# A decoder kernel's rotary attention: the norm applied behind the rotation, and a new merge of the instruction walks

**Trace summary.** The page is one execution under the profiler, slowest core; times in us unless marked ns, Lnnn a source line. Parts: engine busy times, 40 slices in busy tenths (PEclk is TensorE's granted clock), DMA queues, the critical chain, the costliest instruction groups (busy, mean ns, idle before and its releaser), DMA issues.

```text
span 2119.7 us, 39922 instructions
## 1 busy us (share of the span) xinstructions
PE 1751.5 (83%) x14536; PEld 1353.4 (64%) x14536; DVE 1447.3 (68%) x4894; ACT 1043.7 (49%) x2588; POOL 459.4 (22%) x448
## 2 busy tenths in 40 slices
PE   6688999999999477878999788899968866865886
PEld 5455677767766355556887577666648855643775
DVE  6678624776877588688888767766774456667743
ACT  3267534666665456656333354455434445631433
POOL 3300010000001100000556300000265454313442
PEclk9899999999999699889999899999988988985899
DMA  5234067000000888876200423323116544332456
GB/s 176 62 90 115 21 218 245 1 1 1 1 1 28 239 220 241 234 208 199 80 1 8 107 63 88 88 66 87 43 46 193 152 126 100 92 95 79 133 184 187
DMA packets 210603, 228.95 MB, mean 108 GB/s; under 512 B 15508, under 2 KB 178732, under 8 KB 209768
## 3 DMA queue, kind: packets, MB, share of 16 engines
q1 hardware_dynamic: 205416, 216.10, 35.9%
q0 software_dynamic: 4992, 10.30, 1.4%
HBM read 130.96 MB, written 94.98 MB: 107 GB/s over the span
## 4 chain that ended last, share of the span: by engine, by line
PE 43%; DVE 27%; DMA 12%; POOL 7%; ACT 5%; issue 4%; SPq 2%; DVEq 0%; POOLq 0%; ACTq 0%
PE banks L699 38%; DMA skew<-region 3%; PE banks L1014 3%; ACT P L1465 2%; DVE P L1791 2%; DVE region L1871 2%; POOL route L2609 2%; SPq L2633 2%; DMA back<-mask,block_to 2%; POOL sorted L2521 2%; DVE region L1791 2%; DMA stacks<-region 2%; DVE negm L1802 2%; DVE route L1791 1%; DMA P<-skew 1%
## 5 line engine op out<-in xcount | busy, mean ns | idle before, releaser
L2457 POOL TENSOR_TENSOR norms<-norms,consts 128x2 f32<-128x2 f32 x112 | 80.5, 719 | 1258.6 <-DVE norms L1795 1258.2
L1465 ACT ACTIVATE P<-P,negm 128x256 f32<-128x256 f32 x512 | 240.6, 498 | 134.2 <-DVE negm L2043 78.1
L1465 ACT ACTIVATE P<-banks 128x512 f32<-128x512 f32 (+2 forms) x392 | 187.1, 510 | 143.5 <-PE banks L699 140.1
L1802 DVE TENSOR_REDUCE negm<-banks 128x2 f32<-128x512 f32 (+1 forms) x264 | 149.1, 590 | 42.0 <-PE banks L699 38.6
L699 PE MATMUL banks<-kz,qs 128*128 128x256 bf16 (+1 forms) x512 | 123.6, 277 | 44.5 <-DMA kz<-stacks 17.9
L1465 ACT ACTIVATE region<-banks 128x384 f32<-128x384 f32 (+4 forms) x221 | 109.6, 504 | 91.1 <-PE banks L699 62.8
L699 PE MATMUL banks<-xnT,region 128*128 128x256 f32 x544 | 140.4, 393 | 4.0 <-ACT xnT L1465 3.9
L699 PE MATMUL banks<-bands,identb 128*128 128x160 bf16 (+1 forms) x768 | 140.4, 246 | 0.0
L699 PE MATMUL banks<-region 64*128 64x256 f32 (+6 forms) x922 | 128.9, 368 | 13.7 <-ACT region L1465 8.8
L699 PE MATMUL banks<-qs,kz 128*128 128x256 bf16 (+2 forms) x512 | 114.1, 266 | 17.3 <-ACT P L1465 10.9
L699 PE MATMUL banks<-qv,region 128*128 128x256 bf16 (+2 forms) x512 | 115.0, 266 | 13.9 <-ACT P L1465 9.2
(11 more groups left out here) (288 smaller groups left out, 4471.8 us busy)
## 6 DMA issues: line engine op xcount, KB each, us to landing
stacks<-region SPq DMA_DIRECT2D x178, 192.0 KB, 3.0
sorted<-qs SPq DMA_DIRECT2D x4, 4160.0 KB
skew<-region SPq DMA_DIRECT2D x64, 256.0 KB, 4.1
qs<-stacks SPq DMA_DIRECT2D x24, 408.0 KB
kz<-stacks SPq DMA_DIRECT2D x48, 192.0 KB
skew<-region SPq DMA_DIRECT2D x64, 128.0 KB, 3.3
skew_room<-skew SPq DMA_DIRECT2D x32, 256.0 KB, 3.9
P<-skew SPq DMA_DIRECT2D x32, 256.0 KB, 3.9
```

The source lines that it names most:

```text
L1465: return a.e.activation(o, i, f, **kw)
L1802: return v.e.tensor_reduce(o, a, AX, op, negate=negate)
L2457: g.e.tensor_tensor(room[:, :, 0], room[:, :, 0], pows[:, :], ALU.pow).then_inc(done, 1)
```

**Old kernel.**

| What | Before |
|---|---|
| Time, median of 3 runs | 2114.87 us (2108.61 to 2123.14) |
| Span of the profiled execution | 2119.7 us |
| PE matmul busy | 1751.5 us (83%) |
| DVE busy | 1447.3 us (68%) |
| ACT busy | 1043.7 us (49%) |
| POOL busy | 459.4 us (22%) |
| Chain that ended last, by engine | PE 43%, DVE 27%, DMA 12%, POOL 7%, ACT 5%, issue 4% |
| DMA traffic | 228.95 MB, 108 GB/s |

**Task.**

```python
    def _L3_attn_ref(x, Wq, Wkv, Wproj):   # x is normed: 8 x 256 x 128
        ...
        H, KV = (N_HEAD, N_KV_HEAD)        # 16, 4
        d = C // H                         # 8
        ...
        q = q / (jnp.linalg.norm(q, axis=-1, keepdims=True) + EPS)
        k = k / (jnp.linalg.norm(k, axis=-1, keepdims=True) + EPS)
        cos, sin = _rope_tables(T, d)
        cos = cos[None, None]
        sin = sin[None, None]
        q = q * cos + _rotate_half(q) * sin
        k = k * cos + _rotate_half(k) * sin
        k = jnp.repeat(k, n_rep, axis=1)
        v = jnp.repeat(v, n_rep, axis=1)
        ...                                # causal mask with a window of 64
        scores = jnp.einsum('bhqd,bhkd->bhqk', q, k) * scale
        scores = jnp.where(mask[None, None], scores, -jnp.inf)
        attn = jax.nn.softmax(scores, axis=-1)
        y = jnp.einsum('bhqk,bhkd->bhqd', attn, v)
        y = y.transpose(0, 2, 1, 3).reshape(B, T, C)
        return y @ Wproj.T
```

**Patch.** The products with the sine and cosine tables and their sum are made on the values that are not yet divided by their norms, in the stage in which POOL takes the root. They, like the last product, take both token blocks in one instruction each. The values of v are copied behind the sum of squares instead of ahead of it. Behind the root, DVE inverts it as before, multiplies k by it in place, and multiplies q by it while writing it to its reordered place. `v.next(s.var)` only counts, and adds no instruction. All five strings of `TURNS` are new, with more and shorter turns: the table takes 132 lines of the file with what surrounds it instead of 83. The first two lines of three of them are shown.

```diff
@@ -50,83 +50,132 @@
 TURNS = {
-    "tensor": ("11110200210011001200210013001500610021002200210013001500610021002200210013001500710023002100130013003001200200"
-        "21002200200201020040101001210013003110330012003200320011003300330013002100520041003010041030100100100123001200"
...
+    "tensor": ("0200120031110100320013001400410022002100320023001400510011002100210011001100130014002100210031001100210011001500"
+        "1001210020021021002102120110220011002101110020103100301002001200110011001100210011001100110021001100110011001300"
...
-    "vector": ("22110011001200210013003004004100130144134030010013014010040200204100130144020010400100300100120030020023001200"
-        "41010202106311001066010010301034003200470050100300302032133100331002010010660100103011460237002040330030206203"
...
+    "vector": ("0002101010110211011100100210100111002100100100110010010101100100130140011100101100101010011012012010010012001100"
+        "2001201001010110110102001300410020120011010020200100100200100110100300201001001100100103011010104110020010100100"
...
-    "gpsimd": ("19117001001100117011001200210011002100110011d0400d010014001100110011001100110011001100110022001010108001010100"
-        "10010012100300120050011100100100100110170060011100100100100100140011001200e001012003100d0300110011001100110011"
...
+    "gpsimd": ("130101010100140030201001101010012010201110011001001100110010102100110011b010101010100210080103140011001100110012"
+        "0021001100110022001010107001110100100100111004002100210010012100100100100100111002001300210030011100100100100100"
...
 }
...
@@ -1826,6 +1875,7 @@
                 i = v.e.bn_aggr(s.mv[:, t, :], s.stats[:, t, :])
             step(i)
             ts(s.rstd[:, :, :], s.mv[:, :, 1:2], 1e-5, None, ALU.add).then_inc(s.var, 1)
+            v.next(s.var)
             if (s.n, j) == (0, 0):
                 yield
                 cut_row()
@@ -2356,37 +2407,33 @@
             yield
             v.wait_ge(s.f_out, out_before(j) + 2)
             v.wait_ge(consts_sem, V_ONES[s.n])
-            for t in range(TOK):
-                i = v.e.tensor_copy(vv[:, t, :, :, 0:DH], qkv[:, t, n_qk:n_qk + KV, :].unsqueeze(2).to_broadcast([128, G, 4, DH]))
             flat = s.route[:, :, :, :].rearrange("p a t e -> p (a t e)")
             norm2 = flat[:, 0:TOK * n_qk].rearrange("p (t h) -> p t h", t=TOK)
             half = flat[:, 64:64 + TOK * n_qk].rearrange("p (t h) -> p t h", t=TOK)
+            rp = P["rope"].rearrange("p (a t d) -> p a t d", a=2, t=TOK)
+            hd = DH // 2
             step(tt(sq, raw, raw, ALU.mult))
             red(norm2, sq, ALU.add).then_inc(s.var, 1)
+            for t in range(TOK):
+                v.e.tensor_copy(vv[:, t, :, :, 0:DH], qkv[:, t, n_qk:n_qk + KV, :].unsqueeze(2).to_broadcast([128, G, 4, DH]))
+            v.wait_ge(s.var, v.next(s.var))
+            for o in range(2):
+                at, other = slice(o * hd, (o + 1) * hd), slice((1 - o) * hd, (2 - o) * hd)
+                i = tt(sq[:, :, :, at], raw[:, :, :, other], rp[:, 1, :, at].unsqueeze(2).to_broadcast([128, TOK, n_qk, hd]), ALU.mult)
+            step(i)
+            step(tt(raw, raw, rp[:, 0, :, :].unsqueeze(2).to_broadcast([128, TOK, n_qk, DH]), ALU.mult))
+            step(tt(raw, raw, sq, ALU.add))
             yield
             v.wait_ge(s.rstd_ready, v.next(s.rstd_ready))
             step(ts(half, half, 1e-6, None, ALU.add))
             step(v.e.reciprocal(half, half))
             step(ts(half[:, :, 0:H], half[:, :, 0:H], DH ** -0.5, None, ALU.mult))
-            step(tt(raw, raw, half.unsqueeze(3).to_broadcast([128, TOK, n_qk, DH]), ALU.mult))
-            rp = P["rope"].rearrange("p (a t d) -> p a t d", a=2, t=TOK)
-            hd = DH // 2
-            for t in range(TOK):
-                for o in range(2):
-                    i = tt(sq[:, t, :, o * hd:(o + 1) * hd], raw[:, t, :, (1 - o) * hd:(2 - o) * hd],
-                           rp[:, 1:2, t, o * hd:(o + 1) * hd].to_broadcast([128, n_qk, hd]), ALU.mult)
-            step(i)
-            for t in range(TOK):
-                i = tt(raw[:, t], raw[:, t], rp[:, 0:1, t, :].to_broadcast([128, n_qk, DH]), ALU.mult)
-            step(i)
             qn, kn = (s.vw[:, k, :].rearrange("p (t c) -> p t c", t=TOK) for k in range(2))
-            for t in range(TOK):
-                for par in range(2):
-                    i = tt(qn[:, t, par * 64:(par + 1) * 64].rearrange("p (d i) -> p d i", d=DH),
-                           raw[:, t, par:H:2, :].rearrange("p i d -> p d i"), sq[:, t, par:H:2, :].rearrange("p i d -> p d i"), ALU.add)
-            for t in range(TOK):
-                i = tt(raw[:, t, H:, :], raw[:, t, H:, :], sq[:, t, H:, :], ALU.add)
-            step(i)
+            v.chain(tt(raw[:, :, H:, :], raw[:, :, H:, :], half[:, :, H:].unsqueeze(3).to_broadcast([128, TOK, KV, DH]), ALU.mult))
+            for par in range(2):
+                tt(qn[:, :, par * 64:(par + 1) * 64].rearrange("p t (d i) -> p t d i", d=DH), raw[:, :, par:H:2, :].rearrange("p t i d -> p t d i"),
+                   half[:, :, par:H:2].unsqueeze(2).to_broadcast([128, TOK, DH, H // 2]), ALU.mult)
+            v.settle()
             for t in range(TOK):
                 for par in range(2):
                     i = v.e.tensor_copy(kn[:, t, par * 64:(par + 1) * 64].rearrange("p (d g j) -> p d g j", d=DH, g=G),
```

More of the change, by code:

```diff
@@ L99 @@
-    "vector": ("22110011001200210013003004004100130144134030010013014010040200204100130144020010400100300100120030020023001200"
-        "41010202106311001066010010301034003200470050100300302032133100331002010010660100103011460237002040330030206203"
[L101 to L108, removed]
-        "52001500210052001500210012005200240047003500340010101200120013100100102002002400730053002001020101021200301002"
-        "00110011001110020011001120010011001200110012006100230010011100110010010200110230100300101012001200120010200200"
-        "12001200110071002300100111001100100102001002010030100220010021001100110013001100110012001100110011006100330010"
-        "010202010012002320081002200220012001003200301030111001c0012002c0040a0103010n005010302090207300301020100200c301"
-        "03020u023002201030209020030072002001110012001100c31203100b0102010d02501030203010701020100300720010011100c31203"
-        "11050101010n02601030204010602003006200210011001200c3100310030103030k04601030206010930030102200c410030101020201"
-        "01200p026010302130013010e010c010031003010010030203010f0032010c003010302030013020302030028010c04003200301001001"
-        "12050203020110022004200501301100102001001001120d0400510012001200220311001102004001100110012002g002200250012001"
-        "23001300210021002200220032001600110010101100a02007100610022005300120051001010c1200213010b0210022001300120021e0"
-        "31002200100e0300120021e03100220e06501120224001030120100b010022804020200300202012110022002030900200202002002120"
-        "11101020201002110022022002200120030110051001100102001001100202011001210011022200100220031002120022023100100221"
-        "01100210011200200120023001100120021001100152002500110017001100110012001x"),
@@ new lines @@
+    "scalar": ("2210010011001001010011001200110021001300110011003100220021001100120011003100120011002100110012001100110021001100"
+        "2100120011001100210010010011010100101012002101101101010011003001121020013100411002010200131011005200310010100400"
+        "1100220031004500110011001300110011001100210021001100101061003001010012002100101010102100120012002400210020101010"
+        "1200120021001001040101001100100110010400130011001100120011103200101011004010410011003010410031101100200131004401"
+        "0100130101001100200102004200200114001200520011002200130012005100210021004200510021002100130011004200140012001200"
+        "1200110012002400120012001200130011001100310011001100110011002100110011001100110013003200110011001100110011002400"
+        "1100110045001300110022001100120022002200240043001300110011001100120021002100120011002200130011003200120031001200"
+        "1100110022002200230011003200110011003200110011001100120011001100330011001100230011003300110011003100120011002100"
+        "1100210013001200320021001100220021001200120021001100120033002300110033001100110031002300220022002200120032001100"
+        "1100310011001200220021001200230011001100220011001100240011002120010200106001001020101200230102001001010022002100"
+        "1100320021003100310012001200110011001100110011001100220011003100110011001200230031001100310011001100101001001200"
+        "1010110010100100130011001200110011011001001101001010110012001100210031002100100101001001020021001100110011002200"
+        "1100130011001100110021002100310021001100320021001100120011003200320011001200110012004200120011001200321001001200"
+        "2200101002100300130012001100130112100100100110100100110031001001010021001100310111011100120011001100210013001100"
+        "1100110051002100140032001100110021001100110011001100110011001100110021001200210012001100240041003100221003002100"
```

(70 more changed lines are left out.)

46 lines of the change are left out of this document (39 added, 7 removed).

**Predicted.** The prediction took PE, busy 1751.5 of 2119.7 us, and its 368 us of waits, with a small local part around POOL's root, as the limits. 2115 - 12 (front) - 22 (merge) = 2081 us, range 2025 to 2135.

**Outcome.** New time over old: 0.9959, so close to no change.

The kernel after takes 2107.68 us, median of 17 runs (2095.48 to 2114.19), against 2115.97 us, median of 17 (2108.61 to 2124.54), for the kernel before. The ratio is 0.9959, 95% interval 0.9945 to 0.9973: 0.4% or 8.7 us faster.

What follows compares the result with a forecast made beforehand.

Steps and rivals of the forecast that it cites:

- the rotary front: Around POOL's root in rotary attention: each item's path 2.3 us shorter, seven on the path, 16 us, counted as 12 us.
- the merge: In every stage: finer turns of the engines' lists take 6% of PE's 368 us of waits, 22 us.
- The rival: Ahead of the rotary stage: engines wait in line behind unready stages, 45 us more, 2148 us; slower by over 1%: 0.23.

**Why the prediction was wrong.**

The forecast was 2081 us, 34 us less than before, from 12 us for the rotary front and 22 us for the merge. The measured change is 8.7 us (ratio 0.9959, 0.9945 to 0.9973). The direction was right and the time lay in the range, but both terms were mis-sized, and they do not add.

**What decided the outcome.** With the changed code, the new order of the engines' lists wins about 0.7% from rotary attention on and loses about 0.5% ahead of it. With the changed code and the new order from rotary attention on alone the kernel took 0.9908 of the time before (0.9889 to 0.9928); with the new order everywhere, 0.9959; with it ahead of rotary attention alone, 1.0008; with the old order everywhere, 0.9981. So most of the win of the last quarter is given back by what the same merge does before.

**The front of rotary attention** (q and k of each item made ready). The forecast took 2.3 us out of each item's path around the root and counted them seven times on the path that sets the end: 7 x 2.3 = 16 us, cut to 12. About 2 us per item were right for the code: in all of the eight items but one the time from the sum of squares to the written q and k was 11.6 us before, and it is 9.4 to 10.4 us after. That they lie on the path seven times was the step that failed. It was read from the fact that DVE waited seven times for the root. With the changed code alone, in the old order, PE's wait for q and k did fall by 14 us, from 22.4 to 8.2 us, but all its waits in that stretch only from 43.6 to 41.1 us; first and last root stayed 149 us apart, and the kernel took 0.9981 of the time before, 4 us less. By these totals other work of PE's list held the pace.

The root itself was worth still less than its place on the chain of waits said. DVE had waited for it 5.6 us in all, and a shorter root can directly end no more than that wait: replaced by an addition of 0.25 us in the kernel before, its 6.74 us gave 0.9987, 2.8 us. Ahead of the stage behind the root, DVE's list holds work of another item that waits for ACT; without any root that stage starts 5.5 us after the sum of squares, against 6.85 us with one. The 5.6 us do not bound what the moved rotation is worth, since it also fills DVE's wait for ACT: one such wait fell from 2.89 to 1.31 us. In the new order DVE waited for the root 8.4 us with the old code, and the changed code gained 28 us. The Trainium skill, page "PSUM — Partial Sum Buffer", section "Engine vs sequencer instructions", says that the queues of ScalarE, VectorE and GpSimdE are strict FIFO. The trace agrees: with an addition in the place of the root, its result was ready 0.3 us after the sum of squares, and the instruction that needs it ran 5.2 us later all the same, behind an instruction of the previous item that DVE stood idle for 3.02 us to wait for.

**The merge: 6% of PE's 368 us of waits, 22 us.** No row fixed this estimate, and it had the wrong sign for the merge alone: with the old code the new order took 1.0091, 19 us more. With the changed code it takes 0.9959 against 0.9981, about 5 us less. The reason given, that finer turns let an engine go to whichever walk is ready, is wrong as a mechanism: the order is fixed when the program is built, and an engine never chooses. A merge that gains with one code can lose with another. This one needs the short way behind the root: from the first root to the last PE is not busy for 48.5 us with the old code and for 35.2 us with the changed code, where in the old order the same change of code saves 2 us of 42.6.

**The sum.** Adding the two terms was wrong as well. The code is worth 0.2% in the old order and 1.3% in the new one. Moving the rotation beside the root is worth nothing in the old order (1.0006 alone) and 1.0% in the new one (0.9989 against 1.0091).

**The rival** of the forecast, engines waiting in line ahead of the rotary stage for 45 us, named the right place and was too large: 0.27 to 0.5% are lost there, 6 to 11 us. In the traces with the new order about 10 us more lie between layer 1's feed-forward block and the first expert block. What stays open is which part of the order causes it: with the new order from layer 2's attention on the kernel took 0.9941 (0.9920 to 0.9962), which lies between the two cases and settles nothing. Two more things were not tested by themselves: that the waits freed on PE in the old order went to other places of its list, which is read from the totals, and the granted clock, which between the first and the last root was 0.85 with the old code in the new order and 0.94 in the kernel after.

**What to carry to other kernels.**

Size the shortening of a step off the waits that it ends, not off its own length or its share of the chain of waits: the chain names the last to arrive, and here that was last by 0.3 to 1.6 us in front of a step of 6.74 us. To know its worth, replace it by something short and once make it longer; in the new order the root gained nothing shorter and cost everything longer. Work moved beside such a step is another case: look at all waits of the engine that takes it, and then at whether the busiest engine's waits fall in total, or only change their place. When engines' lists are merged statically, code and merge must be timed as a pair, and a new merge is best tried stage by stage: here the changed code with the new order from rotary attention on alone, 0.9908, beats the version that has it everywhere, 0.9959.

**What the runs showed of the hardware that was not expected.**

POOL's power operation takes its time by the element: 6.74 us over 128 x 40 values, 4.15 us over 128 x 24 and 0.70 us over 128 x 2, so about 0.16 us for each value of a partition. An addition over the same 128 x 40 values takes 0.25 us. With DVE's rotation beside it the root takes as long as without: 6740 ns against 6739, both medians of eight.

Taking both blocks in one DVE instruction saves little: six products over 80 and 160 values took 1.29 us, three over 160 and 320 values 1.13 us, as the single ones overlap in the trace by part of their 0.24 and 0.32 us (before).
